# A wide node table (64 features and 4 slot fields) instead of a slot table of its own, in a four-layer graph network

## What was changed

The table `slots` goes. A table `xa` of 68 numbers a node is made from `x` by 100 loads, 100 VectorE copies (`P_xa`) and 100 stores, ahead of the plain nodes, with the four fields' defaults in the last four columns; the scatters write these fields in it. One gather at `src` then brings row and fields together; the gather of `x` at `dst` is made for all 25 blocks ahead of the scatters, into `ring`. The degree scan and the masks come ahead of the plain nodes. Within pass 0 the norm and the slot index are made block by block, and ScalarE copies the source rows to `taken`. The flags are read from `xa` (16 bytes of each 272-byte row) in two loads, now ahead of the loads of pass 1 and of pass 2.

```diff
-    SLOTS = dram("slots", NODES, 4)
+    XA = dram("xa", NODES, WIDE)                # WIDE = D + 4
...
+            def xa_load(k):
+                P_xa.free(sp, "copy", k // 4, k % 4)
+                sp.dma_start(rows_out[:, k % 4, :, :].rearrange("p t f -> p (t f)"),
+                             x[k * PACK:(k + 1) * PACK, :].rearrange("(p t) f -> p (t f)", p=TILE)).then_inc(P_xa.s(f"xl{k % 4}"), 16)
+            def xa_store(k):
+                P_xa.wait(sp, "copy", k)
+                sp.dma_start(XA[k * PACK:(k + 1) * PACK, :].rearrange("(p t) c -> p (t c)", p=TILE), wide[:, k % 4, :])\
+                  .then_inc(P_xa.s(f"xst{k % 4}"), 16)
+            for k in range(4):
+                xa_load(k)
+            for k in range(NODE_CHUNKS):
+                xa_store(k)
+                if k + 4 < NODE_CHUNKS:
+                    xa_load(k + 4)
...
-            run_groups(P_node0, load, store)     # moved behind the loads of the same masks
-            P_node0.all_done(sp)
...
-                sp.dma_start(flag_rows(part), SLOTS.rearrange("(c p t) k -> c (p t k)", c=NODE_CHUNKS, p=TILE)
-                             [:, p0 * TILES * 4:p1 * TILES * 4]).then_inc(s_flags, 16)
+            def load_flags(part):
+                p0, p1 = FLAG_PARTS[part]
+                sp.dma_start(flag_rows(part).rearrange("c (n k) -> c n k", k=4),
+                             XA.rearrange("(c n) k -> c n k", c=NODE_CHUNKS)[:, p0 * TILES:p1 * TILES, D:WIDE]).then_inc(s_flags, 16)
...
+            load_flags(0)                        # after pass 0, before the loads of pass 1
...
+            sp.wait_ge(s_isdst, 1)
+            load_flags(1)                        # before the loads of pass 2
...
-            for c in range(BLOCKS * TILES):      # scatter to SLOTS, then
-                po.indirect_dma_start(
-                    src_info[:, c, :], None, SLOTS,
-                    bass.IndirectOffsetOnAxis(ap=idx_src[:, c:c + 1], axis=0),
-                    bounds_check=NODES - 1, oob_is_err=False).then_inc(s_infod, 16)
             for b in range(BLOCKS):
-                gather_block(ring[:, b], lambda t: idx_src[...], x, NODES - 1, s_gat[b])
-                P_e0.stored(po, "stt", b // 4, b % 4)
-                gather_block(rows2[:, b % 4], lambda t: idx_dst[...], x, NODES - 1, s_xd[b % 4])
+                gather_block(ring[:, b], lambda t: idx_dst[...], x, NODES - 1, gather_sem(po, "xd", b))
+            P_xa.all_done(po)
+            for c in range(BLOCKS * TILES):
+                po.indirect_dma_start(
+                    XA.rearrange("n (q k) -> (n q) k", k=4), bass.IndirectOffsetOnAxis(ap=idx_field[:, c:c + 1], axis=0),
+                    slot_rows[:, c, :], None, bounds_check=NODES * (WIDE // 4) - 1, oob_is_err=False).then_inc(s_scatter, 16)
+            po.wait_ge(s_scatter, BLOCKS * BLOCK_DMAS)
+            for b in range(BLOCKS):
+                P_e0.free(po, "take", b // 4, b % 4)
+                P_e0.free(po, "sc", b // 4, b % 4)
+                gather_block(xin[:, b % 4], lambda t: idx_src[...], XA, NODES - 1, s_xs[b % 4])
...
+            def take(i, u):                      # ScalarE, last stage of each turn
+                ac.wait_ge(s_xs[u], BLOCK_DMAS * (i + 1))
+                P_e0.free(ac, "trp", i, u)
+                act(taken[:, u], xin[:, u, :, 0:D], ACT.Copy).then_inc(P_e0.s("take"), 1)
...
+            for k in range(NODE_CHUNKS):         # VectorE, before the degree scan and the plain nodes
+                P_xa.landed(dv, "xl", k // 4, k % 4)
+                P_xa.stored(dv, "xst", k // 4, k % 4)
+                v.tensor_copy(xin[:, k % 4, :, 0:D], rows_out[:, k % 4, :, :]).then_inc(P_xa.s("copy"), 1)
...
-                tt(scaled[:, u], ring[:, n], spread(by_norm, n), ALU.mult)
-                tt(rows_out[:, u], rows2[:, u], spread(by_dinv2, n), ALU.mult).then_inc(P_e0.s("sc"), 1)
+                own(P_e0, "nrm", n, tt(by_norm[:, n, :], xin[:, u, :, D + 2], by_dinv[:, n, :], ALU.mult))
+                v.tensor_copy(idx_slot[:, n * TILES:(n + 1) * TILES], xin[:, u, :, D].bitcast(I32))
+                tt(scaled[:, u], xin[:, u, :, 0:D], spread(by_norm, n), ALU.mult)
+                tt(rows_out[:, u], ring[:, n], spread(by_dinv2, n), ALU.mult).then_inc(P_e0.s("sc"), 1)
```

More of the change, by code:

```diff
@@ L22 @@
 SKIP = 1 << 20
+WIDE = D + 4
 EPS = 1e-5
@@ L221, in gnn @@
         row_no = sb("row_no", [TILE, 200], I32)
-        src_info = sb("src_info", [TILE, 200, 4])
+        idx_field = sb("idx_field", [TILE, 200], I32)
         ring = sb("ring", [TILE, BLOCKS, TILES, D])
@@ L243, in buffers @@
             return views
-        rows2 = sb("rows2", [TILE, 4, TILES, D])
-        default = ring[:, :, :, :].rearrange("p b t f -> p (b t f)")[:, 0:NODES // TILE * 4]\
-            .rearrange("p (t c) -> p t c", c=4)
+        wide = sb("wide", [TILE, 4, TILES * WIDE])
+        xin = wide[:, :, :].rearrange("p u (t c) -> p u t c", c=WIDE)
+        rows2 = wide[:, :, 0:TILES * D].rearrange("p u (t f) -> p u t f", f=D)
         rows_out = sb("rows_out", [TILE, 4, TILES, D])
@@ L262, in gnn @@
         own_f = arena[:, 4 * KEYS + 3 * PER:4 * KEYS + 6 * PER].rearrange("p (k t) -> p k t", k=3)
-        meta = src_info
+        meta = arena[:, 4 * KEYS + 6 * PER:4 * KEYS + 10 * PER].rearrange("p (c k) -> p c k", k=4)
         rank_i = idx_last
@@ L278, in gnn @@
         P_node0 = Phase(sems, NODE_CHUNKS, {"hid": 1, "relu0": 1, "relu1": 1, **LN}, {"ld": 1, "st": 1})
-        P_e0 = Phase(sems, BLOCKS, {"sc": 1, "tr": 1, "scan": 4, "vec": 1, "hid": 1, "relu0": 1, "relu1": 1, "grow": 1,
+        P_xa = Phase(sems, NODE_CHUNKS, {"copy": 1}, {"xl": 1, "xst": 1})
+        P_e0 = Phase(sems, BLOCKS, {"nrm": 1, "take": 1, "sc": 1, "tr": 1, "scan": 4, "vec": 1, "hid": 1, "relu0": 1, "relu1": 1, "grow": 1,
                                     "tab": 1, "own": 2, "trp": 1, "evs": 1, "hidp": 1, "relup0": 1, "relup1": 1,
@@ L300, in gnn @@
         P_e8 = Phase(sems, BLOCKS, {"sc": 1, "tr": 1, "scan": 4, "vec": 1, "pos": 1, **SIG, "add": 1, **ROW_LN}, {"ld": 2})
-        s_w, s_nat, s_def, s_rows = sem("s_w"), sem("s_nat"), sem("s_def"), sem("s_rows")
+        s_w, s_nat, s_rows = sem("s_w"), sem("s_nat"), sem("s_rows")
         s_const, s_dconst, s_setup, s_tcol, s_ccol = (sem(n) for n in
@@ L306, in gnn @@
         s_info, s_ac_small = sem("s_info"), sem("s_ac_small")
[L307 to L310, removed]
+        s_flags, s_scatter, s_same = sem("s_flags"), sem("s_scatter"), sem("s_same")
+        s_gat = [sem(f"s_gat{u}") for u in range(8)]
+        s_pre = [sem(f"s_pre{u}") for u in range(4)]
+        s_xs = [sem(f"s_xs{u}") for u in range(4)]
         s_final = [sem(f"s_final{u}") for u in range(4)]
@@ L318, in gnn @@
         s_passed_sp, s_passed_pool = sem("s_passed_sp"), sem("s_passed_pool")
-        PASSES = ["xs", "ov0", "ov1", "ov2", "ov3", "ov4"]
+        PASSES = ["xd", "ov0", "ov1", "ov2", "ov3", "ov4"]
         BLOCK_DMAS = 16 * TILES
@@ L329, in flag_rows, with turn_of, gather_sem, preloaded @@
             p0, p1 = FLAG_PARTS[part]
-            return scaled[0:NAT, :, :, :].rearrange("p u t f -> p (u t f)")[:, 0:(p1 - p0) * TILES * 4] if part == 0 else \
-                rows_out[0:NAT, :, :, :].rearrange("p u t f -> p (u t f)")[:, 0:(p1 - p0) * TILES * 4]
+            return scaled[0:NAT, :, :, :].rearrange("p u t f -> p (u t f)")[:, 0:(p1 - p0) * TILES * 4]
+        def turn_of(name, b):
+            return PASSES.index(name) * BLOCKS + (BLOCKS - 1 - b if name == "ov1" else b)
         def gathered(eng, name, b):
-            eng.wait_ge(s_gat[b], BLOCK_DMAS * (PASSES.index(name) + 1))
+            m = turn_of(name, b)
+            eng.wait_ge(s_gat[m % 8], BLOCK_DMAS * (m // 8 + 1))
+        def gather_sem(eng, name, b):
+            m = turn_of(name, b)
+            if m >= 8:
+                eng.wait_ge(s_gat[m % 8], BLOCK_DMAS * (m // 8))
+            return s_gat[m % 8]
+        def preloaded(eng, late, n):
+            m = late * BLOCKS + n
+            eng.wait_ge(s_pre[m % 4], 16 * (m // 4 + 1))
         def same(blk):
@@ L356, in gnn @@
         plain_rows = bufs[0:TILE, :, :].rearrange("p n c -> p (n c)")[:, 24 * COLS:24 * COLS + 4 * TILES * D]\
+            .rearrange("p (u t f) -> p u t f", u=4, t=TILES)
+        taken = bufs[0:TILE, :, :].rearrange("p n c -> p (n c)")[:, 24 * COLS + 4 * TILES * D:24 * COLS + 8 * TILES * D]\
             .rearrange("p (u t f) -> p u t f", u=4, t=TILES)
@@ L420, in _ @@
                 column(name, src)
-            sp.wait_ge(s_dconst, 6)
-            sp.dma_start(SLOTS.rearrange("(p t) c -> p (t c)", p=TILE),
-                         default[:, :, :].rearrange("p t c -> p (t c)")).then_inc(s_def, 16)
             sp.dma_start(b32_rows[:, :], b32.rearrange("(o f) -> o f", o=1).to_broadcast([TILE, D])).then_inc(s_w, 16)
@@ L508, in run @@
                     known(k)
[L511 to L517, removed]
-            run_groups(P_node0, load, store)
```

(115 more changed lines are left out.)

## What the kernel has to compute

```python
x = _layernorm(x + gcn2(x, src, dst))                 # norm = dinv[s] * dinv[d], self loops, 64 -> 128 -> 64
x = _layernorm(x + cgconv(x, edge_attr, src, dst))    # batch norms over edges and nodes
x = _layernorm(x + gin(x, src, dst))                  # x + segment_sum(x[src], dst), linear, batch norm
x = _layernorm(x + sigmoid(gcn2w(x, src, dst, w)))
```

## The kernel as it stood

| | |
|---|---|
| measured, median of 3 | 4651.51 us |
| profiled execution, own time / span | 4644.82 / 4643.1 us |
| PE, DVE, ACT, POOL busy | 2651.8 / 2172.9 / 2017.9 / 2565.1 us |
| plain nodes on PE | about 58 to 485 us |
| degree scan, first to last step | 489.0 to 498.3 us |
| mask loads issued (50 in one run) | 502.21 us, lasting 32.00 us |
| 16-byte scatters, then gathers, on POOL | about 45 to 360, then to 715 us |
| other engines, 560 to 650 us | no instruction |
| first gather of pass 1 | about 1394 us |
| first gather of pass 2 | about 1737 us |

### Profiler output for the unedited kernel

One profiled execution on the slowest core, in us unless ns is written; L12 is line 12 of the kernel. 1 busy time (PEld: TensorE's weight loads), 2 busy tenths in 40 slices (PEclk: granted clock), 3 DMA queues, 4 the chain that ended last, 5 costly groups with the idle time before them and its releaser, 6 DMA issues.

```text
span 4643.1 us, 34553 instructions
## 1 busy us (share of the span) xinstructions
PE 2651.8 (57%) x8404; PEld 1272.6 (27%) x8404; DVE 2172.9 (47%) x3286; ACT 2017.9 (43%) x3436; POOL 2565.1 (55%) x2014
## 2 busy tenths in 40 slices
PE   4999102454553444650366888656886547887330
PEld 1222001232332222330122222223433323333320
DVE  2333102333333333339744666762365866676641
ACT  2666100112121121118678888326576117777321
POOL 4777778888848868860002884000188407860477
PEclk9999555777785557775677889667998769999655
DMA  4555301222222333433453444345233543332321
GB/s 123 128 128 128 65 2 30 65 57 63 59 65 65 85 86 97 105 96 123 156 151 101 127 125 123 104 143 165 88 76 85 165 150 75 83 81 72 84 62 22
DMA packets 335379, 442.14 MB, mean 95 GB/s; under 512 B 126413, under 2 KB 272622, under 8 KB 334925
## 3 DMA queue, kind: packets, MB, share of 16 engines
q1 hardware_dynamic: 245578, 410.94, 29.8%
q0 software_dynamic: 89600, 28.96, 5.7%
HBM read 255.80 MB, written 213.45 MB: 101 GB/s over the span
## 4 chain that ended last, share of the span: by engine, by line
PE 14%; DVE 10%; ACT 10%; DMA 9%; issue 5%; POOL 5%; SPq 2%; POOLq 0%; DVEq 0%; ACTq 0%
PE bank L868 13%; DMA bufs<-x 5%; POOL out L832 5%; DVE bufs L1737 4%; ACT bufs L1225 2%; DVE bufs L1742 2%; DMA bufs<-rows 2%; ACT bufs L1227 1%; ACT bufs L1375 1%; DVE rows_out L1742 1%; DMA tab<-rows_out 1%; ACT bufs L1377 1%; SPq L491 1%; ACT bufs L1250 1%; ACT scaled L1258 1%
## 5 line engine op out<-in xcount | busy, mean ns | idle before, releaser
L802 POOL DMA_INDIRECT ring<-tab,idx_slot x1000 | 1311.8, 1312 | 1504.7 <-issue 526.8
L868 PE MATMUL bank<-bufs,mats 128*128 128x500 f32 (+1 forms) x1650 | 760.5, 659 | 329.7 <-DMA bufs<-x 154.3
L1219 ACT ACTIVATE bufs<-bank,cols 128x500 f32<-128x500 f32 x300 | 199.8, 674 | 782.2 <-PE bank L881 503.6
L1647 DVE SCALAR_TENSOR_TENSOR bufs<-bank,cols,bufs 128x500 f32<-128x500 f32 x300 | 221.6, 739 | 660.6 <-ACT bufs L1227 659.6
L868 PE MATMUL bank<-bufs,C 128*128 128x500 f32 x650 | 428.7, 777 | 169.0 <-DVE bufs L1742 167.6
L868 PEld LDWEIGHTS bank<-bufs,mats 128*128 128x128 f32 (+1 forms) x1650 | 243.3, 201 | 695.8 <-issue 329.3
L851 PE MATMUL bank<-ident,ring 125*128 125x125 f32 x600 | 135.6, 370 | 500.4 <-issue 232.0
L1742 DVE TENSOR_TENSOR bufs<-bufs 128x500 f32<-128x500 f32 x525 | 353.0, 679 | 119.6 <-ACT bufs L1423 65.5
L868 PE MATMUL bank<-bufs,J 128*128 128x500 f32 x700 | 354.8, 624 | 49.2 <-ACT bufs L1219 32.0
L832 POOL DMA_INDIRECT out<-rows_out,idx_last x200 | 239.8, 1199 | 248.1 <-issue 247.5
L1225 ACT ACTIVATE bufs<-bank,cols 128x500 f32<-128x500 f32 x450 | 302.0, 671 | 133.0 <-PE bank L868 107.2
(11 more groups left out here) (219 smaller groups left out, 4473.4 us busy)
## 6 DMA issues: line engine op xcount, KB each, us to landing
x<-bufs SPq DMA_DIRECT2D x250, 250.0 KB
bufs<-x SPq DMA_DIRECT2D x250, 250.0 KB
tab<-rows_out SPq DMA_DIRECT2D x125, 250.0 KB
bufs<-in_xt SPq DMA_DIRECT2D x100, 250.0 KB
out<-rows_out SPq DMA_DIRECT2D x100, 250.0 KB
ring<-tab,idx_slot POOLq DMA_INDIRECT x1000, 3.4
rows<-own SPq DMA_DIRECT2D x50, 250.0 KB
ring<-xr SPq DMA_DIRECT2D x50, 250.0 KB
```

Source lines behind the costliest of these rows:

```text
L802: po.indirect_dma_start(dst[:, place(t), :], None, source, bass.IndirectOffsetOnAxis(ap=index(t), axis=0), bounds_check=bound, oob_is_err= ...
L868: return mm(dst, w, v, start=True, stop=True)
L1219: act(P.B[buf][:, u, :], at_bank(P, u, k), ACT.Square, bias=bias).then_inc(P.s(sq), 1)
L1647: ins = v.scalar_tensor_tensor(out=P.B[out][:, u, :], in0=at_bank(P, u, ky), scalar=bias, in1=P.B[rs][:, u, :], op0=ALU.add, op1=ALU.mult)
```

## On the chip

The kernel needs nearly the same time, 0.3% less.

The changed kernel takes 4631.5 us (median of 9, 4617.39 to 4645.93) against 4649.06 (median of 9, 4637.35 to 4655.78): a ratio of 0.997, 95% interval 0.9957 to 0.9983. It is faster, but by some 18 us and not by 165; the time lies above the forecast range.

The account below looks back on a forecast made before the run. Plain nodes were taken as bound by TensorE, pass 0 by its own 15.5 us a block instead of its gathers. 4651 - 215 (pass 0 ending earlier) + 50 (flag loads) gave about 4,485 us, range 4,410 to 4,610.

Parts of the forecast that it names:

- the size of the copy: Copying x into the wide table ahead of the plain nodes: 176 us at 301 GB/s, about 210 with gathers, ending near 265.
- The order of work: Opening: copy and dst gathers first, degree scan and masks behind the copy, plain nodes from near 320 to near 745 us.
- That pace: Pass 0: with 8 gathers a block (12.6 us) it goes at its own 15.5 us a block, 24 times.
- The drain: End of pass 0: 54 us added after its 24 blocks.
- The loads of the flags from the wide table: Ahead of passes 1 and 2: 50,400 runs of 16 bytes, 60 to 100 us, mostly caught up; 25 us charged each pass.
- The strongest other way that was named: Flag loads: 16-byte runs cost several times as much, about 350 us a load, kernel 4,720 us; slower overall had chance 0.11.
- the 1175 that it went on with: End of pass 0: 24 x 15.5 + 54 us of drain, near 1175 instead of 1392, a gain of about 215.

## Review

### Why the prediction was wrong

**Main cause.** The change wins what it was made for in pass 0, and spends nearly all of it on making the wide table in front. The copy of 100,000 rows (25.6 MB in, 27.2 MB out) took 441 us, from 64.6 to 505.7; the degree scan (9.3 us), the mask loads (32.0 us) and the plain nodes (413 us, bound by TensorE at 98.6%) can only follow it, so pass 0 began at 967.5 us instead of 724.4. From there it ran its 24 turns in 348.5 us instead of 618.3, and 28 us of gain were left when pass 1 began; the kernel ended 18 us (0.3%) faster, and what took the rest of the 28 was not traced.

**Why the copy was slow.** Each of its transfers moves 125 partitions, and such a transfer kept about a third of the DMA engines busy: with nothing else running the DMA share stood at 0.33 and the rate at 125 GB/s. With each transfer cut into pieces of 112 and 13 rows, the same bytes took 199 us at a share of 0.93, and the kernel took 4391.56 us. Cut into 100 and 25 rows, the copy took 279 us and the kernel 4460.97. With two slots in place of four, and whole transfers, it took 508 us, not the double that a round trip would have cost. The Trainium skill, page "DMA: Bandwidth & Descriptors", section "Why a DMA increments its semaphore by 16 and not by 1", says that a transfer of SyncE's queue goes to the largest number of engines up to 16 that divides the slowest dimension of both its sides, and to the lowest-numbered ones; for 125 that is 5. The trace agrees for the copy: the share of SyncE's queue alone, without GpSimd's gathers, was 0.33 with whole transfers, where five of 16 give 0.31, and 0.55 with 100 and 25 rows, where ten engines with 15 rows on the busiest give 0.52. It doesn't bear the rule out for the flag loads of 100 partitions, which by it would go to ten engines (0.63): their queue's share was 0.84 in the 50 us of the first load. The share adds up packet times and can pass 1 (1.05 in a stretch of that load), so it is no strict count of engines; which engines worked, the profile doesn't name.

**The step that failed** was the size of the copy, the term for the wide table in front of the plain nodes: the prediction took 176 us, about 210 with the gathers beside it, from a stretch in which the DMA engines, 0.98 busy, moved 301 GB/s, and had the copy end near 265 us. Measured were 441 us, with the end at 505.7. That stretch, 2 us long, in the pass with the batch norm of the third layer, held loads and stores of 128 partitions beside stores of 125; its rate doesn't carry over to a stream of 125-row transfers alone. With pieces of 112 and 13 rows the copy did end at 261 us, and pass 0 began at 725.8.

**What was right.** The order of work and what hangs on it: scan, masks and plain nodes behind the copy, the dst gathers at the start, pass 0 at its own pace. That pace was forecast as 15.5 us a block, without a reason for the half us under the 16.0 read from the trace, and measured as 14.5. The turns took 13.9 to 14.1 us where TensorE's granted clock was 1.00 (2.4 GHz) and 15.2 to 15.5 where it was 0.89, between the levels of 1.2 and 2.4 GHz; the 16.0 had been read at 0.74, with the engine 50% busy instead of 81%. The forecast said nothing of the clock, so that it came near is in part luck. The drain, from the last scaling to the first gather of pass 1, was forecast as 54 us and measured as 50.

**What was over-priced.** The loads of the flags from the wide table, 16 bytes of each row, were charged 25 us in each of passes 1 and 2 and cost next to nothing: they held the queue for 50 and 43 us, but from the first gather of pass 1 to the first of pass 2 there were 344.0 us against 347.3. GpSimd kept issuing gathers, and the other engines, whose work on a block is shorter than its gathers, caught up. The strongest other way that was named, a flag load of 350 us and a kernel of 4,720 us, did not come: 50,400 runs of 16 bytes needed under 51 us. The loss came from elsewhere, from a copy that no named alternative doubted.

**The sum, mended.** With the copy at 199 us the kernel takes 4391.56, some 93 us under the 4485 forecast for a copy of about 200. In that run pass 0 began at 725.8 instead of 745 (19 us), its 24 turns took 350.0 us instead of 372 (22), the drain took 49 instead of 54 (5), the forecast's own terms add up to 1171 and not to the 1175 that it went on with (4), and the flag loads cost nothing instead of 50 (345.1 us from the first gather of pass 1 to that of pass 2). That is 100 us; the 7 over were not traced.

### What to carry to other kernels

A rate read from a trace belongs to the shape that moved: before a stream of transfers is put on the path, look for a stretch with that partition count alone, and if there is none, price it by the share of engines that one such transfer can use. Where a stage waits for its transfers, a row count such as 125 is worth trying in pieces: here 112 and 13 rows made the copy 2.2 times as fast. And where work is moved to the front, everything that follows in order waits for the slowest of it: of 270 us saved in one pass, 243 had been spent ahead of it.

### What the hardware showed that was not expected

Neither the number of transfers nor the bytes in all set the pace, but the rows that one engine gets (all rows of the copy are of about one size, so rows and bytes on that engine can't be told apart). If a third of the engines means five, a whole transfer puts 25 of 125 rows on each; pieces of 100 and 25 rows put 15 on the busiest, and pieces of 112 and 13 put 8. By proportion these would take 441, 265 and 141 us; 441, 279 and 199 were measured. The last is no longer set by the rows alone: with GpSimd's gathers the share there was 0.93, so the engines were nearly full.

The two flag loads, of 50,400 and 49,600 runs of 16 bytes, held SyncE's queue for 50 and 43 us, with the DMA share at up to 1.08 in windows of 10 us, and GpSimd's gathers went on at their 1.58 us beside them:

```profile
1372.00:1382.00 10.00, 0.00 (x0) 0.00 (x0) 0.00 (x0) 0.00 (x0) 7.87 (x8) 0.50 1.05 26
```
